# Split projections with the scores first, and a gate that reads x2 directly, in a metaformer layer

## Chip, cores and metric

The kernel runs on one core of a Trainium2 chip. The metric is the device time of one execution in microseconds. TensorE (PE) multiplies, VectorE (DVE) and ScalarE (ACT) do elementwise work, GpSimd (POOL) does elementwise work and issues indirect transfers, SyncE (SP) issues most of the other transfers.

## What is computed

x has 8 images of 64 x 64 tokens with 256 channels. All is float32.

```python
x = x + attention(ln(x))              # Wq, Wk, Wv, 8 heads of 32; 5x5 depthwise conv of v; Wo
#   attn_w = softmax(q k^T + mask_w) along each row;    v1  = attn_w @ v
#   attn_h = softmax(q k^T + mask_h) along each column; out = attn_h @ v1
t = t + moe(ln(t))                    # gate of 8 experts, top 1, capacity 10240 tokens
#   logits = ln(t) @ gate_w + gate_b; prob, expert = max(softmax(logits))
#   y = (relu(ln(t) @ w1[e] + b1[e]) @ w2[e] + b2[e]) * prob, for tokens within the capacity
```

## The kernel before

The program has four stages, one behind the other. **Rows**: 128 steps (8 images of 16), each of four image rows, 256 tokens: layer norm, the projections q, k, v, attention along the rows. **Convolution**: a 5x5 depthwise convolution as matmuls with band matrices. **Columns**: 128 steps of four image columns: attention along the columns, the output projection (y), the residual x2, the second layer norm, the gate's logits; and, once per image, the routing of the image before (softmax of the logits, counts, slots), whose result is written to a slot table by 32 indirect transfers. **Experts**: 71 chunks of 512 tokens. The change does not touch the code of the convolution and the experts.

Each engine has its own instruction stream, written by hand as `by_rows(s)` and `by_columns(s)`: within step s the engine also works on the steps before and behind (`s.plus(2)` is two steps ahead, `s.plus(-1)` one back). Engines wait for each other with semaphores (`need(engine, semaphore, count)`); an engine takes its instructions in order, so an instruction that waits holds all behind it. `q.par` is the parity of a step, which picks one of two buffers.

In the rows, TensorE takes in step s: `weights_T(s-1)` (transposes of the exponentials, line 620), `scores(s)` (608), four transposes of the normalised x of step s+2 (640), `values(s-1)` (632), and the projections of s+2 (668 q, 668 k, 675 v). ScalarE takes `take_weights_T(s-1)` (838), xnT of s+2 (854), q and k of s+1 out of PSUM (862, 867), and `exps(s)` (831). VectorE takes `soft(s)` (mask added 1006, maximum 1011, negation 1012), `normalised(s-1)` (1018, 1020), v of s+1 out of PSUM (1122), the normalised x of s+3 (1043), every other step the split of a piece of expert weights into a high and a low part (1136, 1137), and statistics of s+4 (1035). The projections are float32 matmuls: each stands as two instructions in the trace. Each of q, k, v has one PSUM bank, so that the projection of s+2 waits until the one of s+1 is taken out.

In the columns, TensorE takes scores(s) (608), transposes of the attention's output of s-3 (717), transposes of hn of s-5 (640), weights_T(s-1) (620), y of s-3 (733), the gate of s-5 (746), values(s-1) (632). VectorE takes normalised(s-2), soft(s), hn of s-4 (1043: x2 less its mean, times the inverse deviation), x2 and statistics of s-3 (1171, 1035), logits of s-5 (1028), and in steps 7 and 9 to 12 of an image the routing of the image before: `logits_shifted`, `probabilities`, `experts`, `counts`, `slots`. GpSimd takes the inverse deviation of s-4 (1365, 1368), copies of q and k for s+1 out of a whole image (1418), the convolution's result added to the output of s-2 (1426), and in 11 steps per image three of the slot table's transfers (1374). SyncE loads the next image's q and k (two transfers of 2 MB) in step 3 of an image; the small loads of the following steps are issued behind them.

The step's loops over images are real loops on TensorE, ScalarE and VectorE; SyncE and GpSimd are written out in full.

Of the kernel before, what the change touches and what calls it, by code (L numbers as in the profile page):

```python
# [111 lines left out]
def metaformer_kernel(nc, x, mask_h, mask_w, wqT, bq, wkT, bk, wvT, bv, bands, blepe, woT, bo,  # L112
# [43 lines left out]
    with ExitStack() as ctx:  # L156
# [17 lines left out]
        rl = sb("rl", [P, RT, E])  # L174
        rp = sb("rp", [P, RT, E])
        r_eq = sb("r_eq", [P, RT, E])
        r_cum = sb("r_cum", [P, RT, E])
        r_oh = sb("r_oh", [P, E, RT])
        r_pos = sb("r_pos", [P, E, RT])
        r_big = sb("r_big", [P, E, RT])  # L180
# [15 lines left out]
        t_over = sb("t_over", [P, E, CHUNKS])  # L196
        t_chunks = sb("t_chunks", [P, E])
        t_base = sb("t_base", [P, E])
        t_from = sb("t_from", [P, TABLE, E])
# [6 lines left out]
        with ExitStack() as attention:  # L206
# [14 lines left out]
            with ExitStack() as rows_only:  # L221
# [15 lines left out]
                xnT = sbr("xnT", [P, KC, ST])  # L237
                wq_sb, wk_sb, wv_sb = (sbr(n, [P, KC, C]) for n in ("wq_sb", "wk_sb", "wv_sb"))
# [25 lines left out]
            hn = sba("hn", [P, 2, TT, C])  # L264
            oT_sb = sba("oT_sb", [P, 2, ST])
            hT_sb = sba("hT_sb", [P, KC, ST])
            lg_st = sba("lg_st", [P, 2, TT, E])

# [39 lines left out]
        xT_ready, xnT_done = sem("xT_ready"), sem("xnT_done")  # L308
# [22 lines left out]
        stat2, eps2, rstd2, hn_ready = sem("stat2"), sem("eps2"), sem("rstd2"), sem("hn_ready")  # L331
# [25 lines left out]
        SCATTER_FIRST, SCATTER_EACH = 13, 3  # L357
# [41 lines left out]
        def _(sp):  # L399
            for dst, src in ((wq_sb, wqT), (wk_sb, wkT), (wv_sb, wvT), (wo_sb, woT), (gw_sb, gate_w)):  # L400
                sp.dma_start(dst[:, :, :], src.rearrange("(c p) n -> p c n", p=P)).then_inc(consts, 16)
# [189 lines left out]
        def _(pe):  # L591
# [5 lines left out]

            def scores(turn, q, k):
# [45 lines left out]
            def by_rows(s):  # L644
                q = s.plus(-1)
                if q.valid:
                    weights_T(q.index, r_ex)
                if s.valid:
                    need(pe, q_done, s.index + 1)
                    need(pe, k_done, s.index + 1)  # L650
                    scores(s.index, r_q[:, s.par], r_k[:, s.par])
                q = s.plus(2)
                if q.valid:
                    need(pe, xn_ready, q.index + 1)
                    need(pe, xnT_done, q.index)
                    four_transposes(ps_p[0], xn[:, q.par]).then_inc(xT_ready, 1)
# [5 lines left out]
                if q.valid:  # L662
                    need(pe, xnT_done, q.index + 1)
                    for bank, wt, taken, ready in ((1, wq_sb, q_done, q_ready), (2, wk_sb, k_done, k_ready)):
# [8 lines left out]
                    for t in range(TT):  # L673
                        for c in range(KC):
                            last = nc.tensor.matmul(ps_p[3][:, C * t:C * t + C], xnT[:, c, P * t:P * t + P],  # L675
                                                    wv_sb[:, c, :], start=(c == 0), stop=(c == KC - 1))
# [31 lines left out]
            def by_columns(s):  # L708
# [27 lines left out]
                q = s.plus(-5)  # L736
# [82 lines left out]
        def _(act):  # L819
# [26 lines left out]
            def by_rows(s):  # L846
# [4 lines left out]
                if q.valid:  # L851
                    need(act, xT_ready, q.index + 1)
                    need(act, v_ready, q.index)
                    nc.scalar.activation(xnT[:, :, :].rearrange("p c t -> p (c t)"), ps_p[0][:, :], ACT.Copy
# [54 lines left out]
            def by_columns(s):  # L909
# [7 lines left out]
                q = s.plus(-5)  # L917
# [44 lines left out]
        def _(dve):  # L962
# [16 lines left out]

            dve.wait_ge(r_ready, 5)  # L980
# [21 lines left out]
            def soft(turn, m, sc, mx):  # L1002
# [576 lines left out]
```

## Time and profile before

| | us |
|---|---|
| median of 3 runs | 4798.8 (4786.32 to 4800.93) |
| profiled execution, its own time | 4784.58 |
| its span, first to last instruction | 4782.9 |
| PE busy in the span | 4197.8 (88%) |
| DVE busy | 3331.5 (70%) |
| ACT busy | 2617.9 (55%) |
| POOL busy | 2172.8 (45%) |
| mean granted TensorE clock | 0.940 of full speed |

Durations in the rows further down come from this one execution. Matmuls are pipelined: the time from one group's start to the next group's start is what a group costs, and a single matmul's duration is longer than its share.

### The profile page before, as it was taken

The page shows a single profiled execution, that of the slowest core. Times are in us where ns is not written, and L with a number is a line of the kernel's source. Part 1 is how long each engine was busy: PE and PEld are TensorE (multiplying, and loading weights), DVE is VectorE, ACT ScalarE, POOL GpSimd, SP SyncE. Part 2 cuts the span into 40 slices and gives each one's busy share as a digit, 9 for nine tenths or more (in the row PEclk, how much of TensorE's full clock was granted, in tenths as well). Part 3 has the DMA queues.
Part 4 walks back from the last instruction along what each step waited for, and adds up shares of the span by engine and source line. Part 5 has one row for each costly group of instructions (what it writes and reads, how often), then busy time and mean ns, then how long its engine had stood idle before and what let it go on. Part 6 is the DMA issues. An engine that isn't in the chain of part 4 may idle for free.

```text
span 4782.9 us, 136864 instructions
## 1 busy us (share of the span) xinstructions
PE 4197.8 (88%) x53840; PEld 3759.2 (79%) x53840; DVE 3331.5 (70%) x6277; ACT 2617.9 (55%) x6569; POOL 2172.8 (45%) x2266
## 2 busy tenths in 40 slices
PE   6999999999798858887888782899999999999996
PEld 5878778878687758777777772788888898988996
DVE  5677667767533347888878893677777777777776
ACT  4767667767633247665666661444444454444443
POOL 2222222222100035666767677455555565655665
PEclk9999999999899979888889896899999999999998
DMA  6777767777679986556665553132222313132000
GB/s 177 208 203 206 201 196 203 203 200 208 174 170 296 281 241 206 174 127 181 190 182 146 161 127 108 29 109 78 78 79 75 108 45 115 43 112 103 10 0 1
DMA packets 834038, 687.87 MB, mean 144 GB/s; under 512 B 385464, under 2 KB 790352, under 8 KB 825024
## 3 DMA queue, kind: packets, MB, share of 16 engines
q1 hardware_dynamic: 738656, 510.49, 37.8%
q0 software_dynamic: 60000, 127.81, 7.9%
q10 hardware_dynamic: 34816, 41.95, 3.7%
q8 instruction: 365, 5.98, 0.6%
q14 instruction: 201, 1.65, 0.1%
HBM read 637.40 MB, written 292.67 MB: 194 GB/s over the span
## 4 chain that ended last, share of the span: by engine, by line
PE 59%; DVE 10%; issue 9%; DMA 8%; POOL 6%; ACT 4%; SPq 2%; DVEq 0%; ACTq 0%; POOLq 0%
PE ps_t L808 12%; PE ps_s L791 11%; PE ps_p L668 9%; PE ps_s L608 4%; PE ps_p L675 4%; PE ps_t L620 4%; DMA tok_g<-slot_table,slots_of 3%; PE ps_p L701 3%; PE ps_p L733 3%; PE ps_p L640 2%; ACT r_q L862 2%; POOL slot_table L1374 2%; PE ps_s L701 2%; PE ps_t L701 1%; PE ps_t L632 1%
## 5 line engine op out<-in xcount | busy, mean ns | idle before, releaser
L808 PE MATMUL ps_t<-w2x,h_high 128*128 128x256 f32 x4544 | 848.4, 288 | 29.6 <-DVE h_low L1272 29.6
L808 PEld LDWEIGHTS ps_t<-w2x,h_high 128*128 128x128 f32 x4544 | 720.6, 194 | 42.5 <-DVE h_low L1272 36.2
L808 PE MATMUL ps_t<-w2x,h_low 128*128 128x256 f32 x2272 | 648.0, 285 | 0.0
L950 ACT ACTIVATE h_raw<-ps_s,w1x 128x512 f32<-128x512 f32 x568 | 392.0, 690 | 451.6 <-PE ps_s L791 435.3
L791 PE MATMUL ps_s<-fT_high,w1x 128*128 128x512 f32 x2272 | 619.5, 394 | 7.1 <-DMA w1x<-w_halves,weights_of 3.9
L1272 DVE TENSOR_TENSOR h_low<-h_raw,h_high 128x512 fp32r<-128x512 f32 x568 | 383.1, 687 | 338.5 <-ACT h_high L953 338.5
L831 ACT ACTIVATE c_ex<-c_sc,c_max 128x64 f32<-128x64 f32 x2048 | 502.7, 335 | 74.3 <-DVE c_max L1012 73.8
L831 ACT ACTIVATE r_ex<-r_sc,r_max 128x64 f32<-128x64 f32 x2048 | 502.9, 334 | 43.3 <-DVE r_max L1012 40.6
L791 PEld LDWEIGHTS ps_s<-fT_high,w1x 128*128 128x128 f32 x2272 | 423.2, 189 | 101.6 <-issue 8.4
L1464 POOL DMA_INDIRECT xg<-out,tok_g x300 | 316.6, 1055 | 406.3 <-DVE yo L1260 218.8
L1389 POOL TENSOR_TENSOR xb_st<-x_in,bo_sb 128x512 f32<-128x512 f32 x128 | 164.2, 1283 | 637.9 <-DMA x_in<-in_x 637.9
L808 PEld LDWEIGHTS ps_t<-w2x,h_low 128*128 128x128 f32 x2272 | 440.3, 194 | 0.0
L1006 DVE TENSOR_TENSOR r_sc<-ps_s,masks 128x1024 f32<-128x1024 f32 x128 | 156.7, 1225 | 336.9 <-PE ps_s L608 336.9
L953 ACT ACTIVATE h_high<-h_raw 128x512 fp32r<-128x512 f32 x568 | 359.0, 632 | 18.0
L939 ACT ACTIVATE fT_high<-ps_p 128x512 fp32r<-128x512 f32 x144 | 78.4, 596 | 528.6 <-PE ps_p L773 528.6
L791 PE MATMUL ps_s<-fT_low,w1x 128*128 128x512 f32 x1136 | 356.2, 395 | 0.0
L1511 POOL DMA_INDIRECT out<-yo,tok_s x284 | 289.1, 1018 | 86.6 <-issue 86.6
L1418 POOL COPY c_q<-big 128x512 f32<-128x512 f32 x128 | 139.7, 1091 | 371.8 <-issue 370.2
L668 PE MATMUL ps_p<-xnT,wq_sb 128*128 128x256 f32 x1024 | 255.3, 393 | 49.2 <-ACT r_q L862 46.7
L1365 POOL TENSOR_SCALAR veps<-mv 128x2 f32<-128x2 f32 x256 | 62.3, 243 | 514.8 <-DVE mv L1038 501.9
L1374 POOL DMA_INDIRECT slot_table<-r_pair,r_slot_i x256 | 258.0, 1008 | 78.9 <-issue 75.2
L733 PE MATMUL ps_p<-wo_sb,oT_sb 128*128 128x256 f32 x1024 | 271.0, 413 | 0.6 <-ACT oT_sb L914 0.6
(169 smaller groups left out, 9464.6 us busy)
## 6 DMA issues: line engine op xcount, KB each, us to landing
band<-in_bands ACTq DMA_DIRECT2D x128, 320.0 KB, 5.5
v_rows<-v_st SPq DMA_DIRECT2D x256, 132.0 KB, 2.9
v_in<-v_rows SPq DMA_DIRECT2D x128, 264.0 KB
x_in<-in_x SPq DMA_DIRECT2D x128, 256.0 KB, 4.1
xb_rows<-xb_st SPq DMA_DIRECT2D x256, 128.0 KB, 3.5
q_cols<-r_q SPq DMA_DIRECT2D x128, 256.0 KB, 3.0
k_cols<-r_k SPq DMA_DIRECT2D x128, 256.0 KB, 3.6
lepe_rows<-big SPq DMA_DIRECT2D x64, 512.0 KB, 9.4
```

The lines of the kernel that those rows point to most:

```text
L668: last = nc.tensor.matmul(ps_p[bank][:, ST * m:ST * m + ST], wt[:, c, P * m:P * m + P], xnT[:, c, :], start=(c == 0), stop=(c == KC - 1))
L701: last = nc.tensor.matmul(bank[:, :, to], band[:, g % T_RING, ch % GROUP, P * (BLOCKS - 1 - blk):P * (BLOCKS - blk)], v_ch[:, :, of], star ...
L733: last = nc.tensor.matmul(ps_p[1][:, C * t:C * t + C], oT_sb[:, e, P * t:P * t + P], wo_sb[:, e, :], start=(e == 0), stop=(e == 1))
L791: last = nc.tensor.matmul(ps_s[:, f % 2, :], w1_hl[par][w_][:, c, P * f:P * f + P], x_[:, c, :], start=(k == 0), stop=(k == 3 * KC - 1))
L808: last = nc.tensor.matmul(ps_t[:, C * i:C * i + C], x_[:, f, rows], w2_hl[par][w_][:, f, :], start=(k == 0), stop=(k == 3 * FB - 1))
L831: last = nc.scalar.activation(ex[:, line, :], sc[:, line, :], ACT.Exp, bias=mx[:, line:line + 1])
L950: nc.scalar.activation(h_raw[:, f, :], ps_s[:, f % 2, :], ACT.Relu, bias=b1_sb[par][:, f:f + 1]).then_inc(relu_done, 1)
L953: nc.scalar.activation(h_high[:, f, :], h_raw[:, f, :], ACT.Copy).then_inc(h_high_done, 1)
L1272: nc.vector.tensor_tensor(h_low[:, f, :], h_raw[:, f, :], h_high[:, f, :].bitcast(F32), ALU.subtract).then_inc(h_low_done, 1)
L1374: nc.gpsimd.indirect_dma_start(out=slot_t, out_offset=bass.IndirectOffsetOnAxis(ap=r_slot_i[:, t:t + 1], axis=0), in_=r_pair[:, t, :], in_ ...
L1464: nc.gpsimd.indirect_dma_start(out=xg[n % RING][:, i, :], out_offset=None, in_=out_t, in_offset=bass.IndirectOffsetOnAxis(ap=tok_g[:, n % ...
L1511: nc.gpsimd.indirect_dma_start(out=out_t, out_offset=bass.IndirectOffsetOnAxis(ap=tok_s[:, par, i:i + 1], axis=0), in_=yo[par][:, i, :], i ...
```

## The change

In the rows the projections are made of parts. x, normalised and transposed, is kept as a high part (rounded to the float32r format by the copy out of PSUM on ScalarE) and a low part (the remainder, a new subtraction on VectorE that reads the same PSUM bank); the weights Wq, Wk, Wv are split once at the start. Each product becomes three float32r products (high x high, low weight x high, high weight x low): 36 matmuls of 256 columns in a step, where 12 float32 ones (24 instructions) stood. TensorE takes scores(s) ahead of weights_T(s-1). VectorE's `soft` is cut in two, `masked` and `maxima`, and the new subtraction stands between them. The maximum is written negated, and the separate negation is gone, in the rows and in the columns.

In the columns the gate reads x2 itself. The gate's weights are centred once at the start (their column mean is taken off, which takes the mean of x2 off in the product), and the inverse deviation is multiplied into the logits. So hn is gone; transposes and gate move from s-5 to s-4; the logits stand ahead of x2 on VectorE; x2's buffer is now held until its transposes are done. The slot table's transfers go two per step, in 16 steps of an image, in place of three in 11. Some routing tables move to memory that the expert stage reuses.

```diff
-        SCATTER_FIRST, SCATTER_EACH = 13, 3
+        SCATTER_FIRST, SCATTER_EACH = 13, 2
...
             def by_rows(s):                      # TensorE
-                q = s.plus(-1)
-                if q.valid:
-                    weights_T(q.index, r_ex)
                 if s.valid:
                     need(pe, q_done, s.index + 1)
                     need(pe, k_done, s.index + 1)
                     scores(s.index, r_q[:, s.par], r_k[:, s.par])
+                q = s.plus(-1)
+                if q.valid:
+                    weights_T(q.index, r_ex)
                 q = s.plus(2)
                 if q.valid:
                     need(pe, xn_ready, q.index + 1)
                     need(pe, xnT_done, q.index)
+                    need(pe, xT_low_done, q.index)
                     four_transposes(ps_p[0], xn[:, q.par]).then_inc(xT_ready, 1)
...
+                    terms = [(0, xT_high, c) for c in range(KC)] + [(1, xT_high, c) for c in range(KC)] + [
+                        (0, xT_low, c) for c in range(KC)]
+                    for bank, wt, taken, ready in ((1, wq_hl, q_done, q_ready), (2, wk_hl, k_done, k_ready)):
                         need(pe, taken, q.index)
-                        for m in range(KC):
-                            for c in range(KC):
+                        for k, (part, x_, c) in enumerate(terms):
+                            if bank == 1 and k == 2 * KC:
+                                need(pe, xT_low_done, q.index + 1)
+                                settle(pe)
+                            for m in range(KC):
                                 last = nc.tensor.matmul(ps_p[bank][:, ST * m:ST * m + ST],
-                                                        wt[:, c, P * m:P * m + P], xnT[:, c, :],
-                                                        start=(c == 0), stop=(c == KC - 1))
+                                                        wt[part][:, c, P * m:P * m + P], x_[:, c, :],
+                                                        start=(k + m == 0), stop=(k == 3 * KC - 1 and m == 1))
...
             def by_rows(s):                      # VectorE
                 if s.valid:
-                    soft(s.index, 0, r_sc, r_max)
+                    masked(s.index, 0, r_sc)
+                q = s.plus(2)
+                if q.valid:
+                    need(dve, xnT_done, q.index + 1)
+                    need(dve, v_ready, q.index)
+                    settle(dve)
+                    nc.vector.tensor_tensor(xT_low[:, :, :].rearrange("p c t -> p (c t)"), ps_p[0][:, :],
+                                            xT_high[:, :, :].rearrange("p c t -> p (c t)").bitcast(F32),
+                                            ALU.subtract).then_inc(xT_low_done, 1)
+                if s.valid:
+                    maxima(s.index, r_sc, r_max)
...
             def maxima(turn, sc, mx):
                 dve.wait_ge(s_taken, turn + 1)
-                link(nc.vector.tensor_reduce(mx[:, :], sc[:, :, :], AX_X, ALU.max))
-                nc.vector.tensor_scalar(mx[:, :], mx[:, :], -1.0, None, ALU.mult).then_inc(mx_done, 1)
+                nc.vector.tensor_reduce(mx[:, :], sc[:, :, :], AX_X, ALU.max, negate=True).then_inc(mx_done, 1)
...
             def by_columns(s):                   # TensorE
-                q = s.plus(-5)
-                if q.valid:
-                    need(pe, hn_ready, q.index + 1)
+                q = s.plus(-4)
+                if q.valid:
+                    need(pe, x2_ready, q.index + 1)
                     need(pe, hT_done, q.index)
-                    four_transposes(ps_p[2], hn[:, q.par]).then_inc(hT_ready, 1)
+                    four_transposes(ps_p[2], x2_st[:, q.par]).then_inc(hT_ready, 1)
...
             def by_columns(s):                   # VectorE
-                q = s.plus(-4)
-                if q.valid:
-                    need(dve, rstd2, q.index + 1)
-                    need(dve, hT_ready, q.index - 1)
-                    centred(hn[:, q.par], x2_st[:, q.par], 1, TT, hn_ready)
+                q = s.plus(-5)
+                if q.valid:
+                    logits(q)
                 q = s.plus(-3)
                 if q.valid:
                     need(dve, xr_load[q.par], 16 * (q.turn + 1))
                     need(dve, x2_stored[q.par], 32 * q.turn)
+                    need(dve, hT_ready, q.index - 1)
                     need(dve, y_ready, q.index + 1)
...
                     if s.s == SUMS:
+                        need(dve, g_ready, s.index - 3)
                         slots(i)
...
             def logits(q):
+                need(dve, rstd2, q.index + 1)
                 need(dve, lg_stored[q.par], 32 * q.turn)
-                nc.vector.tensor_tensor(
-                    lg_st[:, q.par], ps_p[3][:, 0:TT * E].rearrange("p (t e) -> p t e", t=TT),
-                    gb_sb[:, :].unsqueeze(1).broadcast_to([P, TT, E]), ALU.add).then_inc(lg_ready, 1)
+                settle(dve)
+                for t in range(TT):
+                    last = nc.vector.scalar_tensor_tensor(lg_st[:, q.par, t, :], ps_p[3][:, E * t:E * t + E],
+                                                          rstd[:, q.par, t:t + 1], gb_sb[:, :], ALU.mult, ALU.add)
+                last.then_inc(lg_ready, 1)
```

The v projection is split in the same way (bank 3, x as the stationary operand). At the start stand two matmuls and one VectorE instruction for the centred gate, and six VectorE instructions for the split weights.

## Rows read from the trace of the kernel before

**Rows 1.** Busy time, rows and columns: start:end, us, PE, PEld, DVE, ACT, POOL, PEclk, DMA

```profile
47.00:1294.00 1247.00, 1171.81 (x20761) 1008.98 (x20756) 874.12 (x1761) 889.42 (x2793) 274.52 (x372) 0.99 0.72 203
...
1686.00:2904.00 1218.00, 973.70 (x20464) 894.38 (x20456) 969.30 (x1995) 770.50 (x2439) 771.68 (x851) 0.88 0.60 170
```

**Rows 2.** Timeline of one row step (start us, us, engine, line, what, idle before)

```profile
712.41 1.01 PEld L620 LDWEIGHTS ps_t<-ident,r_ex 128*128 128x128 f32 x8
...
713.59 1.02 PEld L608 LDWEIGHTS ps_s<-r_k,r_q 32*64 32x64 f32 x64 [0.17 <-issue]
...
713.70 1.02 ACT L838 ACTIVATE r_exT<-ps_t 128x1024 f32<-128x1024 f32 x1 [1.87 <-PE ps_t L620]
...
715.38 0.60 ACT L854 ACTIVATE xnT<-ps_p 128x512 f32<-128x512 f32 x1 [0.65 <-PE ps_p L640]
...
715.87 0.83 ACT L862 ACTIVATE r_q<-ps_p,bq_sb 128x256 f32<-128x256 f32 x2
716.18 1.22 DVE L1011 TENSOR_REDUCE r_max<-r_sc 128x16 f32<-128x1024 f32 x1
...
716.82 1.59 PEld L668 LDWEIGHTS ps_p<-xnT,wq_sb 128*128 128x128 f32 x8 [0.48 <-issue]
...
718.88 0.69 DVE L1122 TENSOR_TENSOR v_st<-ps_p,bv_sb 128x512 f32<-128x512 f32 x1
...
721.89 0.14 PEld L620 LDWEIGHTS ps_t<-ident,r_ex 128*128 128x128 f32 x1
```

**Rows 3.** The chain of waits in the experts: 48 float32r matmuls of 256 columns

```profile
3024.25 5.77 PE ps_t L808 x48
```

**Rows 4.** Groups of instructions by line (busy us, mean ns of one, idle before)

```profile
L1242 DVE TENSOR_TENSOR fT_low<-ps_p,fT_high 128x512 fp32r<-128x512 f32 x144 | 92.8, 686 | 12.3 <-ACT fT_high L939 3.2
...
L1043 DVE TENSOR_SCALAR hn<-x_st,mv,rstd 128x256 f32<-128x256 f32 x256 | 144.2, 603 | 17.1 <-POOL rstd L1368 15.8
...
L1012 DVE TENSOR_SCALAR c_max<-c_max 128x16 f32<-128x16 f32 x128 | 51.6, 403 | 4.4
```

**Rows 5.** Timeline of column steps: PE scores, POOL, and DVE's first instruction of a step

```profile
2422.59 1.02 PEld L608 LDWEIGHTS ps_s<-c_k,c_q 32*64 32x64 f32 x64
...
2429.24 0.78 PEld L608 LDWEIGHTS ps_s<-c_k,c_q 32*64 32x64 f32 x34
...
2430.42 0.27 POOL L1365 TENSOR_SCALAR veps<-mv 128x2 f32<-128x2 f32 x1
...
2437.73 0.97 POOL L1374 DMA_INDIRECT slot_table<-r_pair,r_slot_i  x1 [0.30 <-issue]
...
2438.71 0.26 POOL L1365 TENSOR_SCALAR veps<-mv 128x2 f32<-128x2 f32 x1
...
2449.47 0.26 DVE L1018 RECIPROCAL c_rec<-ps_t 128x16 f32<-128x16 f32 x1 [0.16 <-PE ps_t L632]
...
2453.57 0.73 DVE L1043 TENSOR_SCALAR hn<-x_st,mv,rstd 128x256 f32<-128x256 f32 x2
...
2456.30 0.26 DVE L1018 RECIPROCAL c_rec<-ps_t 128x16 f32<-128x16 f32 x1 [0.15 <-PE ps_t L632]
```

**Rows 6.** Timeline: the mask added in step 0 of images 4, 5, 7, and step 8

```profile
2289.61 1.21 DVE L1006 TENSOR_TENSOR c_sc<-ps_s,masks 128x1024 f32<-128x1024 f32 x1
...
2442.74 1.22 DVE L1006 TENSOR_TENSOR c_sc<-ps_s,masks 128x1024 f32<-128x1024 f32 x1
...
2743.78 1.23 DVE L1006 TENSOR_TENSOR c_sc<-ps_s,masks 128x1024 f32<-128x1024 f32 x1
...
2809.55 1.21 DVE L1006 TENSOR_TENSOR c_sc<-ps_s,masks 128x1024 f32<-128x1024 f32 x1
```

**Rows 7.** Timeline: VectorE's first instruction of the routing step 12 and of the next

```profile
2401.47 0.26 DVE L1018 RECIPROCAL c_rec<-ps_t 128x16 f32<-128x16 f32 x1
...
2413.52 0.26 DVE L1018 RECIPROCAL c_rec<-ps_t 128x16 f32<-128x16 f32 x1 [0.38 <-DVE r_tok L1102]
```

**Rows 8.** Timeline: the end of the stall behind an image's q and k loads

```profile
2496.67 0.69 DVE L1171 TENSOR_TENSOR x_st<-ps_p,x_r 128x512 f32<-128x512 f32 x1 [6.06 <-DMA x_r<-xb_rows]
```

More of the change, by code:

```diff
@@ L236, in metaformer_kernel @@
                 xn = sbr("xn", [P, 2, TT, C])
-                xnT = sbr("xnT", [P, KC, ST])
-                wq_sb, wk_sb, wv_sb = (sbr(n, [P, KC, C]) for n in ("wq_sb", "wk_sb", "wv_sb"))
+                xT_high, xT_low = (sbr(n, [P, KC, ST], F32R) for n in ("xT_high", "xT_low"))
+                wq_hl, wk_hl, wv_hl = ([sbr(f"{n}_{part}", [P, KC, C], F32R) for part in ("high", "low")]
+                                       for n in ("wq", "wk", "wv"))
                 bq_sb = sbr("bq_sb", [P, KC])
@@ L267, in metaformer_kernel @@
             lg_st = sba("lg_st", [P, 2, TT, E])
+            rl = sba("rl", [P, RT, E])
+            rp = sba("rp", [P, RT, E])
+            r_eq = sba("r_eq", [P, RT, E])
+            r_oh = sba("r_oh", [P, E, RT])
+            r_pos = sba("r_pos", [P, E, RT])
+            r_big = sba("r_big", [P, E, RT])
+            t_over = sba("t_over", [P, E, CHUNKS])
+            t_from = sba("t_from", [P, TABLE, E])
         w1x = [sb(f"w1x{n}", [P, 2 * HALF + FB], F32R) for n in range(2)]
@@ L596, in _ @@
             pe.wait_ge(made, 5)
+            for c in range(KC):
+                last = nc.tensor.matmul(ps_p[0][:, 0:E], ones[:, :], gw_sb[:, c, :], start=(c == 0), stop=(c == KC - 1))
+            last.then_inc(gate_sums, 1)
+            pe.wait_ge(gate_centred, 1)
             def scores(turn, q, k):
@@ L663, in by_rows @@
                     need(pe, xnT_done, q.index + 1)
-                    for bank, wt, taken, ready in ((1, wq_sb, q_done, q_ready), (2, wk_sb, k_done, k_ready)):
+                    terms = [(0, xT_high, c) for c in range(KC)] + [(1, xT_high, c) for c in range(KC)] + [
+                        (0, xT_low, c) for c in range(KC)]
+                    for bank, wt, taken, ready in ((1, wq_hl, q_done, q_ready), (2, wk_hl, k_done, k_ready)):
                         need(pe, taken, q.index)
-                        for m in range(KC):
-                            for c in range(KC):
+                        for k, (part, x_, c) in enumerate(terms):
[3 more added lines that the diff above has]
+                            for m in range(KC):
                                 last = nc.tensor.matmul(ps_p[bank][:, ST * m:ST * m + ST],
-                                                        wt[:, c, P * m:P * m + P], xnT[:, c, :],
-                                                        start=(c == 0), stop=(c == KC - 1))
+                                                        wt[part][:, c, P * m:P * m + P], x_[:, c, :],
+                                                        start=(k + m == 0), stop=(k == 3 * KC - 1 and m == 1))
                         last.then_inc(ready, 1)
                     need(pe, v_done, q.index)
[L673 to L676, printed above, removed]
+                    for k, (part, x_, c) in enumerate(terms):
+                        for t in range(TT):
+                            last = nc.tensor.matmul(ps_p[3][:, C * t:C * t + C], x_[:, c, P * t:P * t + P],
+                                                    wv_hl[part][:, c, :], start=(k + t == 0),
+                                                    stop=(k == 3 * KC - 1 and t == 1))
                     last.then_inc(v_ready, 1)
```

50 lines of the change are left out of this document (28 added, 22 removed).

## The prediction, written before the change was run

> **What bounds the kernel now.** First the busy time by stage [rows 1]. Rows take 1247 us, 9.82 a step, TensorE busy 94% at a granted clock of 0.99; columns 1218 us, about 9.5 a step, TensorE 80% busy at 0.88. The change touches these two only, so I count steps there and leave the convolution and the experts as they are.
>
> Then the timeline of a row step [rows 2]. Weights_T starts at 712.41 and again at 721.89: 9.48 us, all on TensorE save the 0.48 ahead of the q projection. That wait is a ring with ScalarE: weights_T starts, 1.29 later the copy of its result (1.02), xnT (0.60), q out of PSUM (0.83, from 715.87 to 716.70), 0.12 to the q projection. From there the projections take 721.89 - 716.82 = 5.07 us, 24 instructions at 0.21. VectorE is not late: v is out of PSUM at 718.88 + 0.69 = 719.57, and the v projection, the last third of the 5.07, begins at about 720.2. So the rows are bound by TensorE, and the projections are over half of its step.
>
> Columns have no single bound [rows 5]. A step without waits is 2429.24 - 2422.59 = 6.65 us on TensorE and 2456.30 - 2449.47 = 6.83 on VectorE. GpSimd, in a step with three slot transfers, takes 2438.71 - 2430.42 = 8.29; one transfer is 0.97 and 0.30 before it. In image 7, where the transfers are under way and nothing is loaded, eight steps take (2809.55 - 2743.78) / 8 = 8.22 [rows 6]: GpSimd bounds them. A routing step is VectorE's: step 12 takes 12.05 [rows 7]. And once per image all wait for small loads behind the 4 MB of the next image [rows 8]. Image 4 takes 2442.74 - 2289.61 = 153.1 us [rows 6].
>
> **The change in the rows.** Projections: the experts run 48 float32r matmuls of 256 columns, each with its weight load, in 5.77 us [rows 3], 0.120 each. 36 make 4.32 us for 5.07, so TensorE gives back 0.75 a step. Whether the step gets it depends on two rings.
>
> Ring one, as now through q: scores 1.02, weights_T to its copy 1.29, copy 1.02, xnT to the start of q's copy 0.49, 0.83, hand-over 0.12, 36 matmuls 4.32: 9.09, with 0.17 before the scores [rows 2] 9.26. Scores ahead of weights_T takes the wait for the exponentials out of TensorE's way, but the scores (and with them their 1.02) no longer hide the copy: TensorE waits for it in front of values, about 0.7. That eats most of the 0.75.
>
> Ring two is new. The low part must wait for xnT, and the maximum, normalised and v stand behind it on VectorE; the v projection waits for v. Scores 1.02, to the copy 1.29, copy 1.02, xnT 0.60; the low part as the same operation in the experts, 0.69 [rows 4]; from the maximum's start to v's 718.88 - 716.18 = 2.70, of which the negation goes (an estimate of 0.25 with its hand-over, below the columns' 403 ns [rows 4], since GpSimd does little in the rows), so 2.45; v 0.69; 12 matmuls of the v projection 1.44. Sum 9.20, and three or four hand-overs between engines of 0.05 to 0.12 [rows 2], less some overlap of neighbours on ScalarE: 9.3. Both rings lie below 9.48. I take 9.30, a gain of 0.18 in 127 steps: **23 us**. Bounds: ring one alone (9.1, with every overlap) gives 48; an extra 0.3 in ring two (the semaphore waits that come with the low part, and VectorE's weight split in every other step) gives 9.6, a loss of 15. The exponentials start some 0.5 later behind the maximum, and end before weights_T of the next step asks for them; without that cover each 0.1 is 13 us. What SyncE stores follows v and q as now; if its x load came too late for VectorE's statistics, the mask behind them would be late, which is within the bound of 0.3.
>
> **The change in the columns.** VectorE: hn goes, 2 x 603 ns, and the negation, 403 [rows 4]; the logits become two small instructions in place of one, at most one more of 403, I take 0.2. Gain 1.4 a step in the mean; an undisturbed pair of hn takes 0.73 [rows 5], so 0.8 where nothing disturbs it. The Trainium skill (GPSIMD Engine Reference, Key points) says that GpSimd shares its SBUF interfaces with VectorE and contends with instructions in a 2-port mode or with two SBUF inputs. By that rule the waiting goes with hn, 1.4 in every step that has GpSimd's copies; the pair at 0.73 beside the mean of 1.21 agrees. In plain steps VectorE (6.83) falls below TensorE (6.65): 0.2 a step. In the four routing steps (9 to 12), VectorE being the bound, most of it shows: 1.25 each, 5 per image. Moving gate and transposes one step forward costs nothing: x2 of s-4 is ready in the step before, behind y; their count is unchanged. The new wait of x2 for the transposes of s-5 is over a step earlier; if not, statistics and routing stand behind it.
>
> GpSimd: two transfers less one of 1.27 leave 8.29 - 1.30 = 6.99, in every step of images 2 to 7. Of the 11 steps with three transfers some three lie in the load's stall, eight gain 8.22 - 7.0 = 1.2: 9.6 per image. The load's stall itself (steps 3 to 5) does not shrink; SyncE issues the same transfers. The slots of an image now wait for transfers that end in the same step 12; GpSimd gets to them behind normalised, the copy and two transfers, some 5.5 us into the step and 2 for landing, while `slots` needs its table only 10 us into it: 0, at worst 2 us in seven images, with the next normalised and so weights_T behind it. At the end 16 transfers in place of 8 follow the last step, and eight fewer stood before: GpSimd's total is the same, 0.
>
> Per image 9.6 + 5 = 14.6; images 2 to 7: 88. Images 0 and 1, with few transfers: 13 plain steps at 0.2 each, and 5 once, 10. Sum 98, less some 5 for steps that now sit at three near-equal bounds (6.65, 6.99 and VectorE): **93 us**. Bounds: if only image 7's kind of step gains and the routing half, 45; with the contention gone everywhere, 115.
>
> At the start, the six split instructions cost at most 6 x 0.69 = 4 us, while VectorE waits for the first x: 0.
>
> **Sum.** 23 + 93 = 116 off 4784.6 (span 4782.9 and 1.7 around it): 4669. The median of the runs shown is 14 above that execution; two of three runs lie there, so about half of it is added: **4675**.
>
> **Rivals.**
> 1. *The low part makes ring two the bound and the rows gain nothing or lose.* For it: low part, maximum, normalised and v now stand in a row between xnT and the v projection, where VectorE had 0.6 us in hand. Against it: the sum of 9.20 has 0.28 to spare. Rows 9.5 to 9.8, 0 to 40 us lost, columns 70 to 93 gained: 4700 to 4760.
> 2. *The columns keep their time.* Steps of 7.0 need TensorE, VectorE and GpSimd to run without a gap; what is saved may be waited out at the load's stall or behind GpSimd, which now scatters in every step, the routing ones too. Against it: image 7's 8.22 follows GpSimd's 8.29 closely. Columns 45, rows 0 to 23: 4720 to 4745.
> 3. *Slower: the clock.* TensorE is at 0.99 with 94% busy in the rows and 0.88 with 80% in the columns [rows 1]. In the rows 0.75 of work goes and waits of 0.7 come in. At half clock (1.2 GHz) scores, weights_T and projections in ring one, 6.6 us, double. Once more than 116 / 6.6 = 18 of 128 steps run so, a granted clock of about 0.93 in the rows, the kernel is no faster; at 0.88 (31 steps) it is 90 slower, 4880. Against it: the 0.48 that is there now leaves the clock at 0.99.
> The Trainium skill (TensorE: Matmul & The Clock Gate, Part 1) calls half rate the default that only activity lifts, which would speak for this rival; the rows' 0.99 does not yet show it.
> 4. *More than that:* ring one alone in the rows, all contention gone: 48 + 115, 4625.
>
> **Chances.** Forecast, within 30 us: 0.52. Rival 1: 0.22. Rival 2: 0.12. Rival 3: 0.05. Rival 4: 0.09. About 0.3% (14 us) is what a measurement here can tell from none. Faster 0.93, same 0.03, slower 0.04 (rival 3 in part falls within). The range leaves out rival 3 and the ends of 1 and 4: 4615 to 4750.
>
> **What would show it.** In the rows the step between masks: 9.3, with a wait of some 0.7 ahead of values on TensorE, the low part right behind xnT, the maximum right behind it, the v projection waiting for v by a tenth. In the columns eight steps of image 7 at 7.0, GpSimd at 7.0, image 4 near 138, step 12 near 11; the stall at the image load as long as now. The experts unchanged. Wrong if the projections take more than 0.13 us a matmul (then the rows gain nothing), if the granted clock in the rows falls, or if the mean column step stays over 9.1.

## The result, and the profile of the changed kernel

The changed kernel takes 4759.5 us (median of 6 runs, 4750.6 to 4763.2), the kernel before 4788.2 (6 runs, 4781.8 to 4800.9): a ratio of 0.993, 95% interval 0.9918 to 0.9942. It is faster by some 29 us, where 116 were forecast, and lies above the range, which ended at 4750. Its profiled execution took 4760.86 us, its span is 4759.1.

By stages (busy time, as in [rows 1], each stage in its own window):

```profile
45.00:1264.00 1219.00, 1085.30 (x22254) 999.08 (x22246) 891.74 (x1760) 876.58 (x2792) 277.45 (x372) 0.98 0.73 207
1662.00:2878.00 1216.00, 958.85 (x20448) 884.19 (x20444) 805.25 (x1741) 765.38 (x2440) 764.89 (x847) 0.89 0.59 170
```

The rows took 28 us less. The columns took 1216 us for 1218, though VectorE works 164 us less in them (805.25 for 969.30). The granted clock is as it was, 0.98 and 0.89 for 0.99 and 0.88. So rival 3 is out, the rows gained, and the question is the columns.

A row step of the changed kernel, in the timeline, answers to [rows 2]:

```profile
706.06 0.53 PEld L692 LDWEIGHTS ps_p<-wv_high,xT_high 128*128 128x128 f32 x4 [0.16 <-DVE v_st L1165]
...
707.68 1.02 PEld L618 LDWEIGHTS ps_s<-r_k,r_q 32*64 32x64 f32 x64
...
711.00 1.10 PEld L642 LDWEIGHTS ps_t<-v_st,r_exT 64*64 64x64 f32 x64 [0.93 <-issue]
...
711.65 0.69 DVE L1150 TENSOR_TENSOR xT_low<-ps_p,xT_high 128x512 fp32r<-128x512 f32 x1 [1.42 <-ACT xT_high L872]
...
712.26 0.54 PEld L685 LDWEIGHTS ps_p<-xT_high,wq_high 128*128 128x128 f32 x4 [0.17 <-issue]
712.26 1.21 DVE L1042 TENSOR_REDUCE r_max<-r_sc 128x16 f32<-128x1024 f32 x1
...
715.34 0.53 PEld L692 LDWEIGHTS ps_p<-wv_high,xT_high 128*128 128x128 f32 x4
...
716.96 1.02 PEld L618 LDWEIGHTS ps_s<-r_k,r_q 32*64 32x64 f32 x64
```

716.96 - 707.68 = 9.28 us, where 9.30 was forecast; a wait of 0.93 ahead of values (L642) where 0.7 was; the low part (L1150), then the maximum (L1042) right behind it; and the v projection (L692) waits 0.16 for v in the step before, where a tenth was. Between first and last mask a step takes 9.59 in the mean for 9.82 before: 0.22 in 127 steps, 28 us. Not forecast: from the last row mask to the first column mask 399 us pass for 393.

The columns need a table by step. It is the distance from one mask to the next on VectorE, the median over the images, summed over steps; 15 to 0 goes to the next image's step 0:

| us | before | changed | code 44 later | before, written out | changed, written out |
|---|---|---|---|---|---|
| steps 0 to 2 | 22.9 | 23.5 | 22.4 | 24.0 | 21.1 |
| 3 to 5, the load | 34.2 | 35.4 | 36.2 | 34.5 | 33.7 |
| 6 to 8 | 26.6 | 22.1 | 23.0 | 26.0 | 23.3 |
| 9 to 12, routing | 41.8 | 40.4 | 40.5 | 40.4 | 39.2 |
| 13, 14 | 15.6 | 15.2 | 15.5 | 15.4 | 15.3 |
| 15 to 0 | 11.2 | 15.2 | 11.4 | 7.9 | 7.1 |
| image | 152.3 | 151.7 | 148.9 | 148.2 | 139.8 |

(The last three columns belong to experiments below.) In the second against the first, steps 6 to 8 gained 4.5, and 15 to 0 lost 4.0. By images: image 7, which is written out behind the loop, takes 120.9 us for 129.7, and its first eight steps 7.3 each for 8.2, near the 7.0 forecast; images 1 to 6 together gain 4 us, and image 0 loses 11. TensorE's timeline at 15 to 0, behind image 4:

```profile
2424.61 0.68 PE L618 MATMUL ps_s<-c_k,c_q 32*64 32x64 f32 x11 [4.76 <-issue]
2428.89 1.76 PE L618 MATMUL ps_s<-c_k,c_q 32*64 32x64 f32 x53 [3.59 <-issue]
2430.58 1.11 PE L735 MATMUL ps_p<-ident,o 128*128 128x128 f32 x4
2431.48 1.06 PE L650 MATMUL ps_p<-ident,x_st 128*128 128x128 f32 x4
2432.34 1.92 PE L630 MATMUL ps_t<-ident,c_ex 128*128 128x128 f32 x8
```

Here TensorE's loop over images jumps back. It stops 4.76 us, does 11 of the 64 scores, stops 3.59 more, and waits for nothing that the profile shows ("issue"). What follows is at half rate: weights_T takes 1.92, elsewhere 1.04. The granted clock of these stretches (windows with TensorE alone: us, busy, clock, DMA share, GB/s):

```profile
2424.00:2436.00 12.00, 7.80 (x88) 0.56 0.25 69
2436.00:2444.00 8.00, 8.00 (x197) 1.00 0.44 115
```

0.56 is near the lower of the two levels, 1.2 GHz, and follows 4.76 + 3.59 = 8.35 us of standing; at 1.00 it is back at 2.4. The kernel before has one such stop there:

```profile
2440.58 1.98 PE L608 MATMUL ps_s<-c_k,c_q 32*64 32x64 f32 x64 [4.12 <-issue]
```

The second thing that is new stands at the load of the next image (groups by line, the kernel before and then the changed one):

```profile
L1171 DVE TENSOR_TENSOR x_st<-ps_p,x_r 128x512 f32<-128x512 f32 x128 | 87.4, 683 | 104.6 <-DMA x_r<-xb_rows 68.1 <-PE ps_p L733 36.2
L1028 DVE TENSOR_TENSOR lg_st<-ps_p,gb_sb 128x16 f32<-128x16 f32 x128 | 21.4, 167 | 4.0 <-PE ps_p L746 3.7 <-issue 0.2
...
L1214 DVE TENSOR_TENSOR x_st<-ps_p,x_r 128x512 f32<-128x512 f32 x128 | 88.5, 692 | 151.1 <-PE ps_p L751 139.0 <-DMA x_r<-xb_rows 12.2
L1061 DVE SCALAR_TENSOR_TENSOR lg_st<-ps_p,rstd,gb_sb 128x8 f32<-128x8 f32 x256 | 44.9, 217 | 81.8 <-DMA gate_logits<-lg_st 81.6
```

The logits, now ahead of x2, wait 81.6 us for the store of two steps before, which SyncE issues behind the image load; x2's wait for x_r [rows 8] shrank from 68.1 to 12.2 in all. And x2 now waits 139.0 us for TensorE's y, where it waited 36.2: in most column steps VectorE now waits for TensorE.

### The profile page after: what moved, and what is told of

The parts are those of the page before. It is cut to its first block, busy times and chain, and to the rows that moved or that the text cites. A ratio compares the mean times of both kernels' runs of the same rounds, so it can differ in the third digit from the quotient of the medians.

```text
span 4759.1 us, 140278 instructions
## 1 busy us (share of the span) xinstructions
PE 4093.4 (86%) x55380; PEld 3738.4 (79%) x55380; DVE 3188.1 (67%) x6028; ACT 2601.0 (55%) x6569; POOL 2171.5 (46%) x2266
## 3 DMA queue, kind: packets, MB, share of 16 engines
q8 instruction: 385, 6.31, 0.6%
## 4 chain that ended last, share of the span: by engine, by line
PE 67%; issue 10%; DMA 9%; DVE 6%; POOL 5%; SPq 2%; ACT 1%; DVEq 0%; POOLq 0%; ACTq 0%
PE ps_t L826 12%; PE ps_s L809 12%; PE ps_p L685 8%; PE ps_s L618 5%; PE ps_t L630 5%; PE ps_t L642 5%; PE ps_p L692 4%; PE ps_p L751 4%; PE ps_p L719 3%; DMA tok_g<-slot_table,slots_of 3%; DMA gate_logits<-lg_st 2%; PE ps_p L650 2%; PE ps_s L719 2%; PE ps_t L719 2%; PE ps_p L764 1%
## 5 line engine op out<-in xcount | busy, mean ns | idle before, releaser
L849 ACT ACTIVATE c_ex<-c_sc,c_max 128x64 f32<-128x64 f32 x2048 | 501.7, 335 | 33.5 <-DVE c_max L1042 32.2
L856 ACT ACTIVATE r_exT<-ps_t 128x1024 f32<-128x1024 f32 x128 | 131.1, 1024 | 265.0 <-PE ps_t L630 265.0
L751 PE MATMUL ps_p<-wo_sb,oT_sb 128*128 128x256 f32 x1024 | 261.2, 400 | 11.7 <-issue 11.2
L809 PEld LDWEIGHTS ps_s<-fT_low,w1x 128*128 128x128 f32 x1136 | 213.7, 188 | 49.4
```

The costliest lines, as they stand in the source:

```text
L751: last = nc.tensor.matmul(ps_p[1][:, C * t:C * t + C], oT_sb[:, e, P * t:P * t + P], wo_sb[:, e, :], start=(e == 0), stop=(e == 1))
L809: last = nc.tensor.matmul(ps_s[:, f % 2, :], w1_hl[par][w_][:, c, P * f:P * f + P], x_[:, c, :], start=(k == 0), stop=(k == 3 * KC - 1))
L849: last = nc.scalar.activation(ex[:, line, :], sc[:, line, :], ACT.Exp, bias=mx[:, line:line + 1])
```

## Experiments

A ratio is to the kernel before, run beside each version (medians of 4791 to 4793 us).

**The parts, and the image load in pieces.** Rows part and columns part each alone (both have the routing tables where the changed kernel has them); and both kernels with the load of q and k cut in eight:

```diff
-                        load_image(s.b + 1)              # 2 transfers of 2 MB in step 3
+                        load_piece(s.b + 1, 0)           # 512 KB
+                if s.valid and 3 < s.s < 11 and s.b + 1 < IMGS:
+                    load_piece(s.b + 1, s.s - 3)
```

> The rows part by itself, the columns as before. Theory (the rows gained what was forecast, about 0.22 us a step, and the columns gave nothing): 24 to 29 us faster than before, ratio 0.994 to 0.995, the columns at 9.35 us a step. Rival 1 (the rows part also costs the columns, since more TensorE code stands ahead of their loop and the stop at the loop's start comes at another place): the step 15 to 0 between images at about 15 us instead of 11, ratio 0.998 to 1.000. Rival 2 (the gain of the rows is lost at the hand-over to the convolution): ratio 0.996 to 0.999.

Measured: 0.9993 (0.9982 to 1.0003). The rows step is 9.57 in the mean, 32 us won. But the columns, whose instructions are those of before, became 34 us slower (1220.9 from first to last mask for 1186.9). Rival 1 holds: 15 to 0 is at 13.9, with a second stop of TensorE behind 28 scores, and takes 15 of the 34; image 0 takes another 10, and the rest is scattered over the other steps.

> The columns part by itself, the rows as before. Theory (what plain and scatter steps gain is waited out at the image load and at the stop between images): 0 to 8 us faster, ratio 0.998 to 1.001, steps 2 to 5 of an image at 44 us together, the step 15 to 0 at 15 us. Rival 1 (that stop comes from the place of the code, which the rows part moved): the step 15 to 0 at 11 us, 25 to 30 us faster, ratio 0.994. Rival 2 (the columns part gains the forecast 93 us and the two parts hinder each other): ratio 0.981.

Measured: 0.9999 (0.9985 to 1.0012). 15 to 0 stays at 11.2, which is rival 1's, but the gain that it should have brought did not come. Steps 1 and 4 got slower than in the changed kernel: stops of TensorE for "issue" stand there now. The two parts alone add to 6 us by the medians (4 by the ratios); together they give 29 (33).

> The changed kernel with the next image's q and k loaded in 8 transfers of 512 KB, one in each of steps 3 to 10, in place of 2 of 2 MB in step 3. Theory (the load's end sets the end of steps 2 to 5, so faster steps wait there): those four steps fall from 44 to 30 to 36 us, 8 to 14 us per image in 7 images, 55 to 100 us faster than the changed kernel, ratio 0.973 to 0.982 to the kernel before. Rival (the steps are slow by themselves, by the order of logits and x2): steps 2 to 5 at 40 us or more, ratio 0.990 to 0.994.

Measured: 0.9821 (0.9802 to 0.984), 4710.3 us. Steps 2 to 5 at 33.5 us.

> The kernel before with the same 8 transfers of 512 KB. Theory (the kernel before has less to win from it, since its steps are slower and more of the load lies beside work): steps 2 to 5 from 42 to 36 to 38 us, 25 to 45 us faster, ratio 0.991 to 0.995, so that the change is worth 30 to 70 us more on top of it than it is without. Rival (both gain alike): ratio 0.980 or less, and the change worth 29 us as now.

Measured: 0.9876 (0.9854 to 0.9899), 4736.6 us; steps 2 to 5 at 32.1. The kernel before wins 56 us from the pieces, the changed one 49. The rival holds in that both gain alike: the lump costs both kernels, and it is not where the change's gain went.

**The place of TensorE's code.** Waits on a semaphore that has long come, two to an instruction, ahead of the convolution; 88 of them in the changed kernel, 424 in the kernel before:

```diff
             pe.wait_ge(band_blank, 2)
+            for _ in range(88):
+                pe.wait_ge(band_blank, 2)
```

> The changed kernel with 88 waits on a semaphore that has long come, two to an instruction, put ahead of the convolution on TensorE: the code of the column loop stands 44 instructions later, and nothing else changes. Theory (TensorE stops for its own instructions at fixed places of its code, some 256 instructions or a multiple apart, two such stops now fall together at the loop's start, after 0 and 11 of the 64 scores, and in the kernel before they did not): the second stop moves out of the first scores, step 15 to 0 falls from 15.3 to about 11.2, the stops in steps 2, 3, 5 and 9 move, 20 to 30 us faster than the changed kernel, ratio 0.987 to 0.990. Rival 1 (the stops come from the change's order of work): same places, step 15 to 0 at 15, ratio 0.993 to 0.996. Rival 2 (the place matters, but other stops grow by as much): step 15 to 0 at 11, ratio 0.992 to 0.994.

Measured: 0.9939 (0.9922 to 0.9956): no gain, rival 2. But the places moved as forecast. The jump has one stop, and a later one falls behind 42 scores of step 2, where the kernel before has it (TensorE's timeline, image 4):

```profile
2268.83 1.99 PE L618 MATMUL ps_s<-c_k,c_q 32*64 32x64 f32 x64 [4.27 <-issue]
...
2287.09 0.57 PE L618 MATMUL ps_s<-c_k,c_q 32*64 32x64 f32 x22 [0.96 <-issue]
```

15 to 0 fell by 3.8 us, 19 in all. The rest of the columns lost 16 again, though step 2 gained too. Step 4 takes 10.2 for 6.9, with a new stop in the scores of step 5 (3.2 to 4.2 us in images 1 to 6), of which 2.6 come back in the load's wait of step 5; steps 1, 8 and 10 and image 7 became slower as well.

> The kernel before with 424 such waits, two to an instruction, so that the code of its column loop stands 212 instructions later, and its start as far from the next of those marks (25 instructions) as in the changed kernel. Theory (the place of the code): two stops at the loop's start, after 0 and 11 of the 64 scores, step 15 to 0 from 11.2 to about 15, 15 to 30 us slower, ratio 1.003 to 1.007. Rival 1 (the order of work): step 15 to 0 at 11.2, ratio 0.999 to 1.002 (the waits themselves stand beside other work or cost up to 10 us, once).

Measured: 1.0062 (1.0043 to 1.0081), 33 us by the medians. Two stops at the jump, behind 0 and 11 scores, as in the changed kernel:

```profile
2472.52 0.68 PE L608 MATMUL ps_s<-c_k,c_q 32*64 32x64 f32 x11 [3.96 <-issue]
2475.32 1.76 PE L608 MATMUL ps_s<-c_k,c_q 32*64 32x64 f32 x53 [2.12 <-issue]
```

15 to 0 is 14.1. In the profiled executions 18 us of the loss lie in the columns (1204.7 us from first to last mask for 1186.9): the place of the code. Another 13 lie between the last row mask and the first column mask, where the waits themselves take TensorE 23 us ahead of the convolution; these are not a matter of place. Where the code stands decides which steps stop: shown by both runs.

> Both: the image load in 8 transfers of 512 KB and the code 44 instructions later. If the stops' places cost what the theory says: 20 to 40 us faster than the pieces alone, ratio 0.974 to 0.978. Rival (with pieces the stops are longer wherever they stand): ratio 0.980 to 0.984.

Measured: 0.9817 (0.98 to 0.9834), 9 us below the pieces alone in the medians but within the intervals, so the rival's.

**The logits' wait.** Four buffers:

```diff
-                need(dve, lg_stored[q.par], 32 * q.turn)
+                need(dve, lg_stored[q.s % 4], 32 * (q.b * (STEPS // 4) + q.s // 4))
```

> The changed kernel with four buffers for the logits in place of two, so that the logits' instruction need not wait for the store of two steps before, which stands behind the image load. Theory (the wait only shows where the load's end is felt first, and x2 behind it would wait for x_r as it did before): the wait of the logits goes, a wait of x2 for x_r of 50 to 70 us in 7 comes back, step 5 at 20 us or more, ratio 0.992 to 0.995 as the changed kernel. Rival (the logits ahead of x2 are a new wait of their own): step 5 at 17 us, 20 to 35 us faster than the changed kernel, ratio 0.986 to 0.990.

Measured: 0.9942 (0.9925 to 0.9959). The logits' wait is gone and x2 waits for x_r instead (chain of waits by pairs: us, times, longest):

```profile
DVE x_st L1214 <- DMA x_r<-xb_rows: 93.6, 7, 15.1
```

The load ends when it ends; who waits for it makes no difference.

**What each column edit is worth in the changed kernel.** Three transfers again; hn's two instructions again, into a tile that nobody reads:

```diff
-        SCATTER_FIRST, SCATTER_EACH = 13, 2
+        SCATTER_FIRST, SCATTER_EACH = 13, 3
...
+                    for t in range(TT):
+                        nc.vector.tensor_scalar(hn[:, q.par, t, :], x2_st[:, q.par, t, :], mv[:, q.par, t, 0:1],
+                                                rstd[:, q.par, t:t + 1], ALU.subtract, ALU.mult)
```

> The changed kernel with three slot transfers per step in 11 steps again, in place of two in 16. Only GpSimd's stream changes. Theory (outside the last image the steps with transfers took 7.5 to 7.9 us before, not the 8.2 of the last image, so two per step is worth 0 to 0.7 a step): 0 to 30 us slower than the changed kernel, ratio 0.993 to 0.999, image 7 back at 130 us instead of 121. Rival (the forecast term, 9.6 us per image): 60 us slower than the changed kernel, ratio 1.005.

Measured: 0.9974 (0.9961 to 0.9987). Against the changed kernel's 0.993 that is 21 us, and 11 of them lie in image 7 (132.1 for 120.9). The forecast had 58 in images 2 to 7.

> The changed kernel with the two instructions that hn took on VectorE put back (x2 less its mean, times the inverse deviation, into a tile that nothing reads) ahead of the logits; all else as changed. Theory (in the changed columns VectorE waits for TensorE's y in nearly every step, so its time is not what sets the step): 0 to 15 us slower than the changed kernel, ratio 0.993 to 0.997. Rival (VectorE is the bound, as the forecast has it in the routing steps, 5 us per image and 0.2 in plain steps): 45 us or more slower, ratio 1.002.

Measured: 0.998 (0.9966 to 0.9993), 24 us, between the two. Work of 113.2 us was put back on VectorE; four fifths of it were absorbed in its waits for TensorE (x2 waits 52.5 us for y, where it waited 139.0).

**The order in the rows.**

```diff
+                    weights_T(q.index, r_ex)             # again ahead of the scores
                     scores(s.index, r_q[:, s.par], r_k[:, s.par])
-                    weights_T(q.index, r_ex)
```

> The changed kernel with weights_T ahead of the scores in the rows again. Theory (the two rings of the prediction: with weights_T first TensorE waits for the exponentials, which now stand behind the low part and the maximum, and the copy of weights_T is hidden by the scores): rows at 9.4 to 9.8 a step, 15 to 65 us slower than the changed kernel, ratio 0.996 to 1.006. Rival (the order gives nothing, TensorE's 36 matmuls are the whole gain): rows at 9.3, ratio 0.993. If the rows get shorter than 9.3, the order costs more than it gives.

Measured: 0.9978 (0.9965 to 0.9991), most row steps at 9.49, as the 9.48 before the change; from first to last mask they take 24 us more than the changed kernel's. The timeline: weights_T waits for the exponentials, and the v projection for v.

```profile
709.58 0.86 PEld L630 LDWEIGHTS ps_t<-ident,r_ex 128*128 128x128 f32 x8 [0.68 <-ACT r_ex L849]
...
716.94 0.54 PEld L692 LDWEIGHTS ps_p<-wv_high,xT_high 128*128 128x128 f32 x4 [0.19 <-DVE v_st L1165]
...
719.07 0.86 PEld L630 LDWEIGHTS ps_t<-ident,r_ex 128*128 128x128 f32 x8 [0.63 <-ACT r_ex L849]
```

So the split with weights_T first gains next to nothing in the rows; the scores ahead of weights_T make it pay. The new order without the split was not run.

**No jump.** All steps of TensorE, ScalarE and VectorE written out:

```diff
-            looped_steps(pe, 0, 5, by_columns, settle)   # and the five like it
+            straight_steps(0, 5, by_columns)
```

> The changed kernel with the steps of TensorE, ScalarE and VectorE written out in full for all images, rows and columns, so that no loop jumps back. Theory (the stop at the jump is the load of instructions that stand elsewhere): the step 15 to 0 falls from 16.0 to 9.3 to 10 in the rows and from 15.3 to 7.5 to 9 in the columns, 6 times each, 60 to 90 us faster than the changed kernel, ratio 0.975 to 0.981. Rival (the load of instructions goes with the data's transfers and costs as much in straight code): ratio 0.988 to 0.993.

Measured: 0.9732 (0.9716 to 0.9748), 4664.7 us, 95 below the changed kernel. 15 to 0 in the rows takes 9.21 for 16.0, every other step 9.21 to 9.23 (medians); columns in the table. The windows of the two stages:

```profile
45.00:1215.00 1170.00, 1068.19 (x22268) 990.69 (x22257) 892.39 (x1761) 876.26 (x2792) 276.22 (x372) 1.00 0.76 215
1615.00:2784.00 1169.00, 960.75 (x20467) 884.46 (x20460) 803.65 (x1741) 767.00 (x2440) 764.98 (x848) 0.89 0.62 177
```

In the columns TensorE's and VectorE's work is that of the looped kernel within 2 us, and 47 us of standing are gone.

> The kernel before with the steps of TensorE, ScalarE and VectorE written out in full, as after_straight has it for the changed kernel, so that the two can be compared with no jump in either. Theory (the jumps cost the changed kernel more than the one before, by the place of the code, and hid part of what the change is worth): rows at 9.48 in every step, 45 to 70 us faster than before, ratio 0.985 to 0.991, so that the change is worth 55 to 85 us between the two straight kernels. Rival (the jumps cost both alike): ratio 0.979 to 0.982, the change worth about 30 us as now.

Measured: 0.9882 (0.9858 to 0.9907), 4740.1 us. The change is worth 75 us between the two by the medians, for 29 in the loops (72 and 33 by the ratios; with four runs of each, the 72 are uncertain by some 14).

> The columns part alone, written out in full. Against before_straight it tells what the columns part is worth without the jumps, the image load still in two transfers. Theory (it is worth 30 to 50 us once the place of the code costs nothing): ratio 0.977 to 0.983. Rival (nothing, as in the looped kernel, since the load's end takes it back): as before_straight within 10 us.

Measured: 0.9832 (0.9811 to 0.9852), 4709.0 us: the columns part is worth 31 us without jumps, the rows part the other 44. In the profiled executions the columns alone, from first to last mask, take 1137.1 us for 1179.4, 42 less; part of that is lost outside these masks.

> The kernel before, written out in full and with the image load in 8 transfers of 512 KB. Theory (both gains add, 45 to 70 and 50 to 60 us): ratio 0.974 to 0.980. Rival (the stops for instructions grow beside the pieces and take half of it): ratio 0.981 to 0.985.

Measured: 0.974 (0.972 to 0.9761), 4669.0 us, 123 below the kernel before, where the two gains one by one were 52 and 56.

> The changed kernel, written out in full and with the image load in 8 transfers of 512 KB: the version that the runs so far point to. Theory (the load's end no longer holds steps 3 to 5, and no jump is left): steps 2 to 5 from 41 to 30 us, 45 to 65 us faster than after_straight, ratio 0.960 to 0.964; the change is then worth 70 to 100 us against the same version of the kernel before, near the 116 forecast. Rival (TensorE's stops and the half clock behind them set the columns whatever the rest does): ratio 0.965 to 0.970, and the change worth no more than 60.

Measured: 0.9613 (0.9591 to 0.9636), 4614.2 us, the fastest here. The ratio is the theory's, but the change is worth 55 us then (61 by the ratios), below the theory's 70 to 100. TensorE's stops of 0.3 us or more that end just behind an instruction transfer (last section) sum to 60 us in images 1 to 6, where they were 38 without the pieces; in the kernel before, written out, to 45 for 41. The pieces add 22 us of such stops to the one and 4 to the other, which is of the size of the 20 us by which the change became worth less.

> The changed kernel with TensorE's steps alone written out in full; ScalarE and VectorE keep their loops. Theory (the jump that costs is TensorE's, whose code is the longest): at least three quarters of what all three give, ratio 0.973 to 0.979, step 15 to 0 in the rows at 9.3 to 11. Rival (the jumps of ScalarE and VectorE come at the same time and cost as much): ratio 0.982 to 0.990, the step 15 to 0 at 13 to 15.

Measured: 0.979 (0.9773 to 0.9806), 4687.6 us: TensorE's jump is 72 of the 95, the theory's.

> The changed kernel with ScalarE's and VectorE's steps written out in full, TensorE's looped. Theory: at most a quarter of the gain, ratio 0.988 to 0.993, step 15 to 0 in the rows at 14 to 16 and in the columns at 14 to 15. Rival (their jumps cost as much): ratio 0.980 to 0.986.

Measured: 0.9909 (0.988 to 0.9938), 4747.1 us: ScalarE's and VectorE's jumps are 12.

## Why the prediction was wrong, step by step

**Rows: right.** Step 9.28 for 9.30, the gain 28 us for 23, each wait where it was put. That 28 lies so near 23 is in part luck: written out, the rows gain 47 from first to last mask (1214.7 to 1168.1), and the looped pair gives some of it back at the jumps. The prediction has both sides of the new order, the wait for the exponentials that it removes and the 0.7 that it costs, but not their balance; the run with weights_T first shows that the split gains next to nothing without it. Rival 1 did not come.

**Columns: wrong, 93 us forecast, 1 in the profile (1185.6 us from first to last mask for 1186.9).** The mean column step stayed at 9.34, over the 9.1 that was to show it wrong. Two errors.

The first is a term that was left out. The prediction counts work, rings and data transfers; that TensorE's instructions have to be brought, and that a longer rows program moves the columns' code, is not in it. "Their count is unchanged" was true of the columns' matmuls, and yet their place changed. The jumps cost the kernel before 52 us (4792.3 to 4740.1) and the changed one 95 (4759.5 to 4664.7). At 15 to 0 a jump costs 11.2 - 7.9 = 3.3 us in the columns before and 15.2 - 7.1 = 8.1 in the changed ones, in the rows 14.7 - 9.5 = 5.2 and 16.0 - 9.2 = 6.8. Each stage has five.

The second is the size of the columns' terms, which the written-out pair shows without jumps: 8.4 us per image for 14.6, and 31 us for 93 as a run.
- "Eight gain 8.22 - 7.0": the 8.22 was read in image 7 [rows 6]. In the looped images steps 0 to 2 took 7.6 in the mean, and that steps with a stop of TensorE gain little from a faster GpSimd fits this, but was not tried by itself. Written out, the kernel before does run at 8.16 to 8.19 in steps 1 to 3, and the steps outside load and routing gain 6.4 for 9.6. With three transfers back in the changed kernel only 21 us were lost for 58. Image 7 was taken for all.
- "Most of it shows: 1.25 each, 5 per image": the routing steps gained 1.5, written out 1.2. VectorE was not the bound alone: x2 waits for y now, 139.0 us in all. VectorE's time did go, 164 us or 1.28 a step for the 1.4 forecast, but most of it was not on the path. (The 1.28 agree with the Trainium skill's rule on the shared interfaces, GPSIMD Engine Reference, Key points, as the prediction used it; they are VectorE's time and not the step's.)
- "The load's stall itself does not shrink": right, and it even took 1.2 us more, since steps 3 and 4 reach it sooner (6.7 and 6.9) and wait there. Rival 2 had this. Pieces show that it is common to both kernels.
- The logits' second instruction, priced at 0.2, took 0.18 a step (44.9 us for 21.4). The wait for the store that their move brought is not in the prediction; it replaced x_r's and cost nothing, as the run with four buffers shows.
- Image 0 took 158.0 us for 146.8, behind the convolution's stores. With either part changed it took 152 to 162 in every run, with the code of before 147 to 153. The stretch ahead of it, from the last row mask to the first column mask, is longer too, 394 to 402 us for 391 to 394 (leaving out the run with 424 waits). The parts have the moved routing tables in common; the cause was not tried and stays open.

Put back one by one, the transfers and hn's work cost 21 and 24 us, and yet the columns in the loops gained 1: the dearer jumps took 5 x (8.1 - 3.3) = 24 and image 0 took 11; some 9 of the 45 remain, not located.

Rival 2 named the outcome (the columns keep their time) and its number missed: 4720 to 4745 rests on columns that still gain 45.

So without jumps the change is worth 75 of the 116 us; some 46 of these (75 less 29) are lost in the looped pair, 5 x (8.1 - 3.3) + 5 x (6.8 - 5.2) = 32 of them in the steps that jump, and the other 14 were not located and lie within the uncertainty. 41 were never there. That remainder is the columns' miss (31 for 93) less what the rows gave above their forecast (44 for 23).

## What to carry to other kernels

Read the step between two turns of a loop by itself, and a loop body's steps in the middle turns, not the last. Where the busiest engine stops with "issue" and no releaser, count its instructions to the stop, and see whether an instruction transfer has landed just ahead of the stop's end. If the stop moves with the code, the time before and after a change holds a part that the change did not earn, and a pair of written-out kernels tells how much. An engine's saved time counts only up to the engine that waits next; put the work back without its use and see.

## What the runs showed of the hardware

Instructions come over DMA queues of their own, and not for nothing (queues: packets, MB, share of 16 engines; the changed kernel, then with TensorE's steps written out, then with ScalarE's and VectorE's):

```profile
q8 instruction: 385, 6.31, 0.6%
q14 instruction: 211, 1.73, 0.1%
```

```profile
q8 instruction: 359, 5.88, 0.5%
q14 instruction: 211, 1.73, 0.1%
```

```profile
q8 instruction: 385, 6.31, 0.6%
q14 instruction: 150, 1.23, 0.1%
```

q8 changes with TensorE's code and q14 with the others'. 6.31 MB in 385 packets is 16.4 KB each. The Trainium skill (Runtime: NRT & Kernel Launch, Instruction fetch mechanics) gives blocks of 16 KiB, 256 instructions, fetched ahead in order, and a stop where a jump leaves the fetched part.

The trace of the changed kernel agrees. At the jump shown above two packets of q8 land at 2421.62 and 2422.90 us and the next at 2427.42; the two stops end 1.7 and 1.5 us behind the last one landed. In all of the columns TensorE stops some 80 times for 0.3 us or more with no releaser. 47 of these stops lie at whole multiples of 256 of TensorE's instructions from one another within a turn of the loop (to within two), and each ends 1.2 to 1.6 us after a packet of q8 has landed; the first stops at the five jumps end 1.7 to 2.3 us after one. So they are waits for instructions.

By the same section of the Trainium skill crossing a block is mostly hidden. Not here: in the columns, where a step is 330 instructions of TensorE, single crossings cost 0.3 to 4 us with no jump near (3.2 to 4.2 in step 5 of the code 44 later, up to 4.0 in the written-out kernel with pieces). The rows written out take 9.21 to 9.24 in nearly every step, with 359 instructions in one (5749 in their loop's body). That the columns' crossings wait behind the data's transfers fits the longer stops beside the pieces; it was not tried by itself.
